# Three of eight gelu low-half subtractions move from VectorE to GpSimd

### What does this kernel compute?

```python
h = h + _L1_attn_ref(_layernorm(h), W_attn, W_proj)   # att = polymax(q k^T / 4), causal
# polymax: 0.001 * (x*x + 1 for x > 0, 1 - 0.01*x for -100 <= x <= 0)

def _L1_ffn_ref(x, w_up, w_down):                     # x = layernorm(h)
    h = jax.nn.gelu(_ternary_linear(x, w_up), approximate=False)   # 256 -> 1024
    return _ternary_linear(h, w_down)                               # 1024 -> 256

def _ternary_linear(x, w):
    ...
    x_norm = x / (rms(x) + EPS)
    return jnp.einsum('bsd,fd->bsf', x_norm, w_q)
```

### Which lines change?

GpSimd subtracts tiles 0 to 2 of the low halves of each slot and counts them on a semaphore of its own, `gp_out`. VectorE subtracts tiles 3 to 7 and counts them on `gl_out`. TensorE's Gram product and ScalarE's next gelu wait for both counts accordingly. A semaphore that nothing waited for (`thr_ok`) is dropped.

```diff
+        gp_out = sem("gp_out")
+        POOLED = 3
...
+            def low_half_in(g, f):
+                if f < POOLED:
+                    pe.wait_ge(gp_out, POOLED * g + f + 1)
+                else:
+                    pe.wait_ge(gl_out, (NF - POOLED) * g + f - POOLED + 1)
+
             def gram(g, f):
 
-                pe.wait_ge(gl_out, NF * g + f + 1)
+                low_half_in(g, f)
...
             def B3_down_last(g):
 
                 for f in range(NF):
-                    pe.wait_ge(gl_out, NF * g + f + 1)
                     gram(g, f)
...
                     if f == 0 and not first(g):
-                        act.wait_ge(gl_out, NF * g)
+                        act.wait_ge(gl_out, (NF - POOLED) * g)
+                        act.wait_ge(gp_out, POOLED * g)
...
                 if routed == "last":
                     p_rstd(ve3_ok, g + 3, ve, rstd, rstd3_ok)
+                for f in range(POOLED):
+                    pool.wait_ge(gh_out, NF * g + f + 1)
+                    pool.tensor_tensor(G_lo[:, f, :], g32[f], G_hi[:, f, :], ALU.subtract).then_inc(gp_out, 1)
...
-                g_parts(g, 0, NF)
+                g_parts(g, POOLED, NF)
```

More of the change, by code:

```diff
@@ L236, in build @@
         tab_lo_ok, tab_mm, tab_ok, tab_t, tabT_ok, th_neg = sems("tab_lo_ok tab_mm tab_ok tab_t tabT_ok th_neg")
-        th_ok, th_set, thr_ok, top_step, tz_ok, u_ok = sems("th_ok th_set thr_ok top_step tz_ok u_ok")
+        th_ok, th_set, top_step, tz_ok, u_ok = sems("th_ok th_set top_step tz_ok u_ok")
         up_mm, V2_zero, v_mm, v_out, ve1_mv, ve1_ok = sems("up_mm V2_zero v_mm v_out ve1_mv ve1_ok")
@@ L1255, in setup_B @@
                     dve.scalar_tensor_tensor(out=ternary, in0=w, scalar=thr[:, n:n + 1], in1=spare[:, n, :],
-                                             op0=ALU.is_gt, op1=ALU.subtract).then_inc(thr_ok, 1)
+                                             op0=ALU.is_gt, op1=ALU.subtract)
             def stats(g, st_, mv_, ve_, in_st, in_mv, in_ve, tiles=range(TILES)):
```

### What does the profiler show before the change?

The page is one execution under the profiler, slowest core; times in us unless marked ns, Lnnn a source line. Parts: engine busy times, 40 slices in busy tenths (PEclk is TensorE's granted clock), DMA queues, the critical chain, the costliest instruction groups (busy, mean ns, idle before and its releaser), DMA issues.

```text
span 811.8 us, 26981 instructions
## 1 busy us (share of the span) xinstructions
PE 691.7 (85%) x11581; PEld 492.2 (61%) x11581; DVE 616.6 (76%) x1393; ACT 425.7 (52%) x653; POOL 89.3 (11%) x76
## 2 busy tenths in 40 slices
PE   5878999999999999965783789899999998888766
PEld 4565676767685858654372557565767665565634
DVE  6676878888888888688477777878979896656643
ACT  4535455554546373543324484956667682745413
POOL 0101212020202020100000101001010100000000
PEclk9889999999999999986875999999999999999959
DMA  9025202020201000200000000000000000000000
GB/s 313 34 77 185 80 0 78 0 78 0 78 0 58 19 0 2 105 2 1 0 2 2 1 3 27 3 28 2 26 0 0 26 3 27 2 27 2 29 1 27
DMA packets 8547, 27.40 MB, mean 34 GB/s; under 512 B 3617, under 2 KB 4385, under 8 KB 6945
## 3 DMA queue, kind: packets, MB, share of 16 engines
q1 hardware_dynamic: 8480, 26.42, 9.1%
HBM read 22.22 MB, written 4.19 MB: 33 GB/s over the span
## 4 chain that ended last, share of the span: by engine, by line
PE 50%; DVE 19%; ACT 16%; issue 11%; SPq 2%; DMA 1%; POOL 1%; DVEq 0%; ACTq 0%; POOLq 0%
PE PS L378 7%; PE PS L327 6%; PE PS L389 5%; PE PS L488 4%; PE PS L717 3%; PE PS L368 3%; PE PS L763 3%; PE PS L477 3%; PE PS L432 3%; DVE mx L1351 3%; DVE Pm L1357 3%; ACT w_s L1056 3%; PE PS L751 2%; PE PS L443 2%; PE PS L707 2%
## 5 line engine op out<-in xcount | busy, mean ns | idle before, releaser
L920 ACT ACTIVATE PT<-PS 128x512 f32<-128x512 f32 x64 | 36.7, 596 | 70.2 <-PE PS L477 70.2
L730 PE MATMUL PS<-xT,wqkv_h 128*128 128x512 f16 x256 | 64.1, 398 | 9.1 <-DVE xT L1729 4.6
L368 PE MATMUL PS<-ident_s,xn 128*128 128x128 f32 x256 | 43.7, 303 | 25.7 <-DVE xn L1272 12.6
L327 PE MATMUL PS<-tokW_h,w_s 128*128 128x256 f16 x504 | 58.5, 273 | 0.0
L913 ACT ACTIVATE Pm<-Pm 128x1024 f32<-128x1024 f32 x32 | 33.1, 1054 | 46.7 <-DVE Pm L1357 46.7
L730 PEld LDWEIGHTS PS<-xT,wqkv_h 128*128 128x128 f16 x256 | 23.4, 101 | 47.7 <-ACT w_s L1056 16.2
L368 PEld LDWEIGHTS PS<-ident_s,xn 128*128 128x128 f32 x256 | 31.1, 150 | 34.8 <-ACT vbuf L1023 11.1
L327 PEld LDWEIGHTS PS<-tokW_h,w_s 128*128 128x128 f16 x504 | 48.6, 98 | 5.8
L443 PE MATMUL PS<-kM,qT 32*64 32x128 f32 x2048 | 51.6, 292 | 0.0
L1260 DVE BATCH_NORM_STATS2 st<-H 128x6 f32 (+1 forms) x128 | 46.3, 413 | 2.5
L477 PE MATMUL PS<-ident_s,Pm 128*128 128x128 f32 x256 | 41.1, 297 | 7.3 <-DVE Pm L1357 7.0
(11 more groups left out here) (250 smaller groups left out, 1587.7 us busy)
## 6 DMA issues: line engine op xcount, KB each, us to landing
work<-in_x SPq DMA_DIRECT2D x7, 1536.0 KB, 6.4
out<-H SPq DMA_DIRECT2D x8, 512.0 KB, 2.6
w_s<-in_w SPq DMA_DIRECT2D x3, 1024.0 KB, 6.9
work<-in_x SPq DMA_DIRECT2D x3, 512.0 KB, 5.5
wup_s<-in_wup SPq DMA_DIRECT2D x1, 1024.0 KB, 6.2
wdn_s<-in_wdn SPq DMA_DIRECT2D x1, 1024.0 KB, 6.9
w_s<-in_tokW SPq DMA_DIRECT2D x3, 256.0 KB, 4.1
wup_s<-in_wqkv SPq DMA_DIRECT2D x1, 768.0 KB, 7.7
```

The source lines that it names most:

```text
L327: m = pe.matmul(dst, halves_[xi][:, k, rows], w[:, wi, k, cols], start=(n == 0), stop=(n == 3 * chunks - 1))
L368: m = pe.transpose(PS[:, bank, t * P:(t + 1) * P], xn[:, t, c * P:(c + 1) * P], ident_s[:, :])
L730: m = pe.matmul(PS[:, UP_BANKS[f % 3], :], wup_h[:, c, f * P:(f + 1) * P], part[:, c, :], start=(k == 0), stop=(k == 2 * C - 1))
```

### How fast was the old version?

| what | value |
|---|---|
| time, median of 3 runs | 810.17 us (809.11 to 811.44) |
| the profiled execution's own time | 813.9 us |
| its span in the profile | 811.8 us |
| TensorE (PE) busy | 691.7 us, 85% |
| VectorE (DVE) busy | 616.6 us, 76% |
| ScalarE (ACT) busy | 425.7 us, 52% |
| GpSimd (POOL) busy | 89.3 us, 11% |
| chain that ended last | PE 50%, DVE 19%, ACT 16%, issue 11%, POOL 1% |

### What was expected?

Second-half path: GELU on ScalarE, then TensorE, with VectorE narrowly off it. A 2.2 us wait less 0.31 us saved loses 1.9 us a slot, 13 us over seven slots; with some taken off, 820 us, range 809 to 827.

### Faster or slower?

Slower: a run takes 0.96% more time than it did.

The kernel with the change takes 819.29 us (median of 4 runs, 817.96 to 821.50), the kernel before 810.81 us (median of 4, 809.11 to 813.22). The ratio is 1.0096, 95% interval 1.0058 to 1.0133: slower by about 8.5 us. The profiled execution of after took 817.96 us, with a span of 815.9 us.

A forecast was written before the change was run, and what follows sets the result against it.

The forecast's parts named there:

- GpSimd and VectorE exclude each other on these operations: GpSimd subtractions during VectorE's polynomials: each engine keeps the other out, as 1.97 against 0.61 us on 128x256 had shown.
- One subtraction takes 1.2 us on GpSimd: Each low-half subtraction moved to GpSimd: 512 elements cost twice 0.61, or 1.2 us.
- The delay of the last polynomial: VectorE's four polynomial operations, second half: subtractions hold them back 0.8, 1.2 and 1.2 us, so the last ends 3.2 us later.
- The wait of the value product: TensorE, second half of the value product: due at about 659.3, it waits 2.2 us for the last polynomial at 661.5.
- The reserve ahead of it: Before the value product's second half: last polynomial ends at 658.25, product due at about 659.3, forecast as 1.0 us.
- Taking some off 13 us because GpSimd would get in less often: Seven slots with polynomials of a next one: 13 us loss, reduced because GpSimd may get in less often than assumed.
- VectorE's relief: Three subtractions fewer on VectorE: gains only the 0.31 us wait per slot inside TensorE's Gram product.
- The last slot loses nothing: Last slot of the loop: no polynomials of a next slot and TensorE is its limit, so no loss.

### Why was the prediction right, and where it missed?

The main cause: GpSimd's subtractions read SBUF, and they and VectorE's operations with both inputs in SBUF hold each other off. GpSimd gets its high halves just when VectorE makes the next slot's four polynomial operations, so three of the four grow from 1.22 us to 1.92, 1.98 and 2.17 us (in one slot; much the same in all seven), and TensorE waits for the last one before the second half of the value product. The wait is 1.06 to 1.50 us in each of seven slots, 9.0 us in their sum, for a loss of 8.5 us (810.81 to 819.29). With the second semaphore and the split waits kept and all eight subtractions back on VectorE, the ratio to the kernel before was 1.0006; with GpSimd filling memory at the same places, without reading but for 4 columns, it was 0.9977, and the polynomials took 1.22 us. So neither the waits nor GpSimd's presence costs the time; its subtractions do. That the reads of SBUF are what matters in them is the difference between the subtraction and the fill, and was not tried with an operation that only reads. The Trainium skill (SBUF — State Buffer, Who interferes with whom) says that a VectorE instruction with two SBUF inputs contends with a GpSimd instruction that reads SBUF and not with one that only writes it; the 1.92 to 2.17 us beside the subtractions and the 1.22 us beside the fills agree.

Point by point:

- **GpSimd and VectorE exclude each other on these operations:** right. The clue before the change was a 256-column GpSimd product that took 0.61 us alone and 1.97 us beside a VectorE operation with both inputs in SBUF.
- **One subtraction takes 1.2 us on GpSimd:** right; 1.15 us with the way free.
- **The delay of the last polynomial, forecast as 0.8 + 1.2 + 1.2 = 3.2 us:** mis-sized. It was 0.70 + 0.76 + 0.95 = 2.4 us in the slot that starts its polynomials at 658.73 us of the trace, and 2.47 us a slot on the mean. The forecast charged the second and third subtraction with their whole 1.2 us. In that slot each ended 1.0 us after the polynomial that had held it off (661.67 after 660.65, 663.77 after 662.76), and the next polynomial ended 1.1 us after that (662.76 and 664.84), where one takes 1.22 us undisturbed. Ahead of the second polynomial a gap of 0.1 us was there before the change as well. Which part of an operation holds the other engine off, no run shows.
- **The wait of the value product, 2.2 us a slot:** mis-sized by the same term. The reserve ahead of it, forecast as 1.0 us, was right. By the trace's records of the single matmuls, the second half of the product began 0.96 to 1.25 us after the last polynomial had ended, in the seven slots before the change; where it waits for the polynomial it begins 0.14 or 0.15 us after, so 0.8 to 1.1 us were to spare. In the slot named above it was 0.8 us: counted from the start of the first polynomial, the second half began after 5.92 us before the change and after 7.52 us with it, so 1.6 us of the 2.42 us of delay are paid. TensorE shows 1.06 us of that as idle time; the rest lies in its first half, which ended 0.4 us later, and in the 0.2 us by which the two halves overlapped before.
- **Taking some off 13 us because GpSimd would get in less often:** the reason was wrong. GpSimd got in all three times in each of the seven slots; each time cost less. That 820 us came so near 819.29 is luck.
- **VectorE's relief is worth 0.31 us a slot, a gap in the Gram product:** wrong. A gap of 0.32 or 0.33 us stands at the same place with eight, seven, six and five halves on VectorE, and three of the seven slots had no gap in their Gram product before the change. With GpSimd filling instead of subtracting, VectorE's freed time went into waiting for TensorE's Gram product: 29.2 us in the second half, against 15.2.
- **The last slot loses nothing:** borne out by the lines; with no polynomials beside them, the three subtractions took 3.39 us together, and TensorE's products have no idle time ahead of the first Gram product there. Its weight loads have a gap of 0.42 us at that place, as they had before the change.

The loss is not in proportion to the work moved. With one tile on GpSimd the ratio was 0.9981 (0.9949 to 1.0014) and with two 1.0013 (0.9983 to 1.0042): the first delay of 0.7 us fits into the reserve of 0.8 to 1.1 us, the second passes its end, and the third is paid in full. TensorE's wait for the polynomials in the second half of the kernel grew by 0.0, 2.8 and 9.3 us with one, two and three tiles. What stays open is why the gaps of TensorE without a visible releaser were so small with the change: 2.3 us in its profiled execution, against 7.1 us before and 7.3 to 9.2 us in the four variants (none of the tiles on GpSimd, the fills, one tile and two). That a later TensorE finds them partly over would fit, but no run was made on that.

### What carries over to other kernels?

Before you move an elementwise operation from VectorE to an idle GpSimd, look at what VectorE does at that moment, not at GpSimd's 11% busy share: here three subtractions of 0.68 us on VectorE became 2.47 us of delay in its polynomials, all of it ahead of the result that TensorE waits for. To take work off an engine that nobody waits for is no gain; ask first which wait would end earlier. And find the reserve ahead of the consumer, here 0.8 to 1.1 us: a first delay of 0.7 us left TensorE's wait as it was, and the third, of 0.95 us, was paid in full.

### What did the runs show of the hardware that was not expected?

- The two engines took turns, operation by operation: subtraction, polynomial, subtraction, polynomial, subtraction, polynomial. Neither starved, although VectorE had its four operations queued in close order.
- The time in which an engine is held off stands in the trace as duration of the operation, not as idle time: 1.22 us became 1.92 to 2.17 on VectorE and 1.15 became 2.13 on GpSimd, with no wait listed between them. VectorE's busy time was 619.1 us after and 616.6 before, although 16.4 us of subtractions had left it. An operation of one shape with two durations was the mark to look for.
- Even 4 columns are held: a subtraction of 128x4 took 0.20 us alone and 0.58 us when a polynomial ran, to 0.05 us after the polynomial's end.
